# Half-tile score banks, a third maximum bank, and the split of the maximum moved to VectorE

### What does this kernel compute?

```python
q = shape(query_states @ wq, T)          # 32 x 16 heads x 56 x 8
k = shape(key_value_states @ wk, S)      # 32 x 16 heads x 1500 x 8
v = shape(key_value_states @ wv, S)
scores = jnp.einsum('bhtd,bhsd->bhts', q, k) + bias
weights = jax.nn.softmax(scores, axis=-1)
attn = jnp.einsum('bhts,bhsd->bhtd', weights, v)
return attn.reshape(B, T, D) @ wo
```

### What was edited?

Scores: `st_ps` becomes three single banks, each holding half a tile (4 head pairs); the score matmuls, the bias additions and the exponentials go by halves. `max_ps` gets a third bank. The maximum is reduced by VectorE into spare columns of the value accumulator's bank and split there into three bf16 parts by four more VectorE instructions; one bf16 matmul against an identity transposes all three parts, one step later than before; ScalarE makes one copy instead of two, GpSimd's three subtractions go, and one DMA replaces three. The third key projection moves from step 6 to step 7. VectorE's last operations on the output move from step 9 to step 7, and GpSimd scales the reciprocals before the first key split instead of after it.

```diff
+ST_BANKS, MAX_BANKS = 3, 3
-        max_ps = ctx.enter_context(nc.psum_tensor("max_ps", [P, 2, 512], F32))
-        st_ps = ctx.enter_context(nc.psum_tensor("st_ps", [P, 2, 2, 512], F32))
+        max_ps = ctx.enter_context(nc.psum_tensor("max_ps", [P, MAX_BANKS, 512], F32))
+        st_ps = ctx.enter_context(nc.psum_tensor("st_ps", [P, ST_BANKS, 512], F32))
+        nm_ps = pv_ps[:, 512 - 2 * PAIRS:512].rearrange("q (i p) -> q i p", i=2)
...
-                4: ("k", 0, 3), 5: ("k", 1, 3), 6: ("k", 2, 3), M0: ("nmt", 0, 1)}
-        NM, REC_A, REC_B, XH = M0 - 1, 4, 5, 9
+                4: ("k", 0, 3), 5: ("k", 1, 3), 7: ("k", 2, 3), NMT: ("nmt", 0, 1)}
+        NM, REC_A, REC_B, XH = M0 - 1, 4, 5, 7
...
-                wait(pe, s_ex, batch(g, u) * ST + j - 1)
-                for p in range(PAIRS):
-                    mm = nc.tensor.matmul(st_ps[0:K, j % 2, p // 4, (p % 4) * TT:(p % 4 + 1) * TT],
...
-                mm.then_inc(s_st, 1)
+                for h in range(2):
+                    w = 2 * (batch(g, u) * ST + j) + h
+                    wait(pe, s_ex, w - ST_BANKS + 1)
+                    for p in range(4):
+                        mm = nc.tensor.matmul(st_ps[0:K, w % ST_BANKS, p * TT:(p + 1) * TT],
...
+                    mm.then_inc(s_st, 1)
...
-                wait(pe, s_mr, batch(g, u + lag) * CHUNKS + n - 1)
+                wait(pe, s_mr, batch(g, u + lag) * CHUNKS + n - MAX_BANKS + 1)
...
+                        nc.tensor.matmul(misc[0:3 * PAIRS, 0:TT], nm3[:, :, :].rearrange("q i p -> q (i p)"),
+                                         ident_b[:, :], start=True, stop=True).then_inc(s_nt, 1)
...
-                        nc.tensor.transpose(misc[0:PAIRS, 0:TT], nmax[:, :], m.ident[0:TT, 0:TT]).then_inc(s_nt, 1)
...
-                        nc.vector.tensor_reduce(nmax[:, :], m.cmax[:, (u + 1) % 2, :, :].rearrange("q c p -> q p c"),
-                                                AX.X, ALU.max, negate=True).then_inc(s_nm, 1)
+                        nc.vector.tensor_reduce(nm_ps[0:TT, 0, :], m.cmax[:, (u + 1) % 2, :, :].rearrange("q c p -> q p c"),
+                                                AX.X, ALU.max, negate=True).then_inc(s_n0, 1)
+                        dve.wait_ge(s_n0, b + 2)
+                        nc.vector.tensor_copy(nm3[:, 0, :], nm_ps[0:TT, 0, :]).then_inc(s_n1, 1)
+                        dve.wait_ge(s_n1, 2 * b + 3)
+                        nc.vector.tensor_tensor(nm_ps[0:TT, 1, :], nm_ps[0:TT, 0, :], nm3[:, 0, :], ALU.subtract).then_inc(s_n1, 1)
+                        dve.wait_ge(s_n1, 2 * b + 4)
+                        nc.vector.tensor_copy(nm3[:, 1, :], nm_ps[0:TT, 1, :]).then_inc(s_n2, 1)
+                        dve.wait_ge(s_n2, b + 2)
+                        nc.vector.tensor_tensor(nm3[:, 2, :], nm_ps[0:TT, 1, :], nm3[:, 1, :], ALU.subtract).then_inc(s_nm, 1)
...
-                        nc.scalar.activation(e_sb[0:K, j % E_RING, :].rearrange("p (a c) -> p a c", a=2),
-                                             st_ps[0:K, j % 2, :, 0:HALF], ACT.Exp).then_inc(s_ex, 1)
+                            nc.scalar.activation(e_sb[0:K, j % E_RING, h * HALF:(h + 1) * HALF],
+                                                 st_ps[0:K, w % ST_BANKS, 0:HALF], ACT.Exp).then_inc(s_ex, 1)
...
-                            nc.scalar.copy(nmp[:, 0, :], misc[0:PAIRS, 0:TT])
-                            nc.scalar.copy(nm_left[:, :], misc[0:PAIRS, 0:TT]).then_inc(s_nr, 1)
+                        nc.scalar.copy(nmp[:, :], misc[0:3 * PAIRS, 0:TT]).then_inc(s_nr, 1)
...
-                split_k(g, u, 0)
                 if live(g, u - 1):
                     pool.wait_ge(s_rc, 2 * b)
...
+                split_k(g, u, 0)
                 split_k(g, u, 1)
-                if live(g, u + 1):
...
-                    nc.gpsimd.tensor_tensor(nmp[:, 1, :], nm_left[:, :], nmp[:, 0, :],
-                                            ALU.subtract).then_inc(s_np, 1)
...
-                    for i in range(3):
-                        sp.dma_start(m.qst[M_ROW + i:M_ROW + i + 1, (u + 1) % RING, :, :],
-                                     nmp[:, i, :]).then_inc(s_md[(u + 1) % 2], 16)
+                    sp.dma_start(m.qst[M_ROW:AUG, (u + 1) % RING, :, :],
+                                 nmp[:, :]).then_inc(s_md[(u + 1) % 2], 16)
```

More of the change, by code:

```diff
@@ L106, in reduce_scores @@
         return nc.vector.tensor_tensor_reduce(
-            out=m.near_out[:, p % 2, :], in0=src[0:TT, 0:FIRST_CH], in1=m.near_nat[:, p, :],
+            out=m.near_out[:, p % MAX_BANKS, :], in0=src[0:TT, 0:FIRST_CH], in1=m.near_nat[:, p, :],
             scale=1.0, scalar=LOWEST, op0=ALU.add, op1=ALU.max, accum_out=m.cmax[:, r, 0, p:p + 1])
@@ L506, in cross_attention_block @@
         e_sb = sb("e_sb", [P, E_RING, HT])
-        nmax = sb("nmax", [TT, PAIRS])
-        nmp, nm_left = sb("nmp", [PAIRS, 3, TT], BF16), sb("nm_left", [PAIRS, TT])
+        nm3, nmp, ident_b = sb("nm3", [TT, 3, PAIRS], BF16), sb("nmp", [3 * PAIRS, TT], BF16), sb("ident_b", [TT, TT], BF16)
         x_sb, den, rec = sb("x_sb", [P, PIECES * T]), sb("den", [P, PIECES * T]), sb("rec", [P, PIECES * T])
         own, x_own = sb("own", [P, PIECES]), sb("x_own", [P, PIECES * T])
-        max_ps = ctx.enter_context(nc.psum_tensor("max_ps", [P, 2, 512], F32))
-        st_ps = ctx.enter_context(nc.psum_tensor("st_ps", [P, 2, 2, 512], F32))
+        max_ps = ctx.enter_context(nc.psum_tensor("max_ps", [P, MAX_BANKS, 512], F32))
+        st_ps = ctx.enter_context(nc.psum_tensor("st_ps", [P, ST_BANKS, 512], F32))
         pv_ps = ctx.enter_context(nc.psum_tensor("pv_ps", [P, 512], F32))
         misc = ctx.enter_context(nc.psum_tensor("misc", [P, 512], F32))
+        nm_ps = pv_ps[:, 512 - 2 * PAIRS:512].rearrange("q (i p) -> q i p", i=2)
         s_w, s_own = sem("w"), sem("own")
@@ L525, in cross_attention_block @@
         s_kf, s_ve, s_ex, s_xr, s_nr, s_dr = (sem(n) for n in ("kf", "ve", "ex", "xr", "nr", "dr"))
-        s_kr, s_k3, s_np, s_ro = sem("kr"), sem("k3"), sem("np"), sem("ro")
+        s_kr, s_k3, s_ro, s_n0, s_n1, s_n2, s_ib = (sem(n) for n in ("kr", "k3", "ro", "n0", "n1", "n2", "ib"))
         s_nb, s_nm, s_rc, s_xo, s_xh, s_kz = (sem(n) for n in ("nb", "nm", "rc", "xo", "xh", "kz"))
@@ L568, in cross_attention_block @@
         PAIRED = ST // 2
-        HEAD_MISC = {4: ("k", 0, 3), 5: ("k", 1, 3), 6: ("k", 2, 3), M0: ("nmt", 0, 1),
-                     9: ("v", 0, 1), 10: ("v", 1, 1), 11: ("v", 2, 1)}
+        NMT = M0 + 1
+        HEAD_MISC = {4: ("k", 0, 3), 5: ("k", 1, 3), 7: ("k", 2, 3), NMT: ("nmt", 0, 1),
+                     8: ("v", 0, 1), 10: ("v", 1, 1), 11: ("v", 2, 1)}
         MISC = {0: ("v", 0, 1), 1: ("v", 1, 1), 2: ("v", 2, 1), 3: ("den", 0, -1),
-                4: ("k", 0, 3), 5: ("k", 1, 3), 6: ("k", 2, 3), M0: ("nmt", 0, 1)}
-        NM, REC_A, REC_B, XH = M0 - 1, 4, 5, 9
+                4: ("k", 0, 3), 5: ("k", 1, 3), 7: ("k", 2, 3), NMT: ("nmt", 0, 1)}
+        NM, REC_A, REC_B, XH = M0 - 1, 4, 5, 7
         def max_items(g, u, j):
@@ L607, in scores @@
                 if j == 0:
-                    pe.wait_ge(s_md[u % 2], filled(g, u, 2, 48))
-                wait(pe, s_ex, batch(g, u) * ST + j - 1)
+                    pe.wait_ge(s_md[u % 2], filled(g, u, 2, 16))
                 K = st_rows(j)
-                for p in range(PAIRS):
-                    mm = nc.tensor.matmul(st_ps[0:K, j % 2, p // 4, (p % 4) * TT:(p % 4 + 1) * TT],
-                                          m.kst[0:AUG, u % RING, p, j * P:j * P + K],
-                                          m.qst[0:AUG, u % RING, p, :],
-                                          start=True, stop=True)
-                mm.then_inc(s_st, 1)
+                for h in range(2):
[3 more added lines that the diff above has]
+                        mm = nc.tensor.matmul(st_ps[0:K, w % ST_BANKS, p * TT:(p + 1) * TT],
+                                              m.kst[0:AUG, u % RING, 4 * h + p, j * P:j * P + K],
+                                              m.qst[0:AUG, u % RING, 4 * h + p, :],
+                                              start=True, stop=True)
+                    mm.then_inc(s_st, 1)
             def max_chunk(g, u, item):
@@ L627, in max_chunk @@
                     pe.wait_ge(m.s_kl[r], filled(g, u + lag, RING, 96))
-                wait(pe, s_mr, batch(g, u + lag) * CHUNKS + n - 1)
-                max_scores(nc, m, max_ps[:, n % 2, :], r, c, p).then_inc(s_mx, 1)
+                wait(pe, s_mr, batch(g, u + lag) * CHUNKS + n - MAX_BANKS + 1)
+                max_scores(nc, m, max_ps[:, n % MAX_BANKS, :], r, c, p).then_inc(s_mx, 1)
             def value_pair(g, u, t):
                 n = batch(g, u)
-                wait(pe, s_ex, n * ST + t + 2)
+                wait(pe, s_ex, 2 * (n * ST + t + 2))
                 if t == 0:
@@ L663, in iteration @@
                         max_chunk(g, u, chunks[0])
+                    user = misc_user(g, u, j)
```

(65 more changed lines are left out.)

### What did one profiled run look like?

The page is one execution under the profiler, slowest core; times in us unless marked ns, Lnnn a source line. Parts: engine busy times, 40 slices in busy tenths (PEclk is TensorE's granted clock), DMA queues, the critical chain, the costliest instruction groups (busy, mean ns, idle before and its releaser), DMA issues. The chain is left out here.

```text
span 1077.5 us, 25611 instructions
## 1 busy us (share of the span) xinstructions
PE 963.8 (89%) x10410; PEld 653.0 (61%) x10410; DVE 716.9 (67%) x1510; ACT 605.2 (56%) x1071; POOL 410.6 (38%) x418
## 2 busy tenths in 40 slices
PE   6673679999999999999999999999989998799996
PEld 4461256666666666666666666666666666545564
DVE  6654557787788778788777877887877783540014
ACT  2320256666666666667666666666666666352232
POOL 6510635444445555544444555555444400000000
PEclk9855789999999999999999999999999999899999
DMA  8619465656657655565666665555665420300000
GB/s 222 203 17 171 109 205 169 192 175 185 192 167 207 186 179 166 165 191 169 193 192 183 187 189 179 167 165 182 179 184 161 149 66 2 110 0 1 1 9 26
DMA packets 57388, 156.10 MB, mean 145 GB/s; under 512 B 23936, under 2 KB 36152, under 8 KB 54200
## 3 DMA queue, kind: packets, MB, share of 16 engines
q1 hardware_dynamic: 56744, 152.85, 48.3%
q10 hardware_dynamic: 528, 1.63, 0.4%
HBM read 111.63 MB, written 42.63 MB: 143 GB/s over the span
## 5 line engine op out<-in xcount | busy, mean ns | idle before, releaser
L770 ACT ACTIVATE e_sb<-st_ps 128x896 f32<-128x896 f32 (+1 forms) x384 | 354.4, 925 | 150.3 <-DVE st_ps L715 90.5
L109 DVE TENSOR_REDUCE cmax<-max_ps 112x1 f32<-112x512 f32 x512 | 337.5, 683 | 149.3 <-PE max_ps L99 149.2
L99 PE MATMUL max_ps<-kst,qst 111*112 111x512 bf16 x760 | 282.9, 400 | 37.1 <-PEq L118 13.9
L612 PEld LDWEIGHTS st_ps<-qst,kst 114*128 114x128 bf16 (+1 forms) x3072 | 191.6, 101 | 85.4 <-issue 41.8
L822 POOL TENSOR_TENSOR kpart<-k_left,kpart 128x500 bf16<-128x500 f32 x90 | 102.5, 1139 | 353.0 <-ACT k_left L788 348.4
L612 PE MATMUL st_ps<-qst,kst 114*128 114x112 bf16 (+1 forms) x3072 | 215.5, 213 | 16.4 <-DMA qst<-nmp 16.2
L106 DVE CUSTOM_DVE_ANT_0 near_out<-max_ps,near_nat 112x476 bf16<-112x476 f32 x248 | 153.9, 649 | 26.2 <-PE max_ps L99 26.2
L99 PEld LDWEIGHTS max_ps<-kst,qst 111*112 111x112 bf16 x760 | 92.0, 129 | 106.4 <-DVE cmax L109 38.9
L642 PE MATMUL pv_ps<-e_sb,vals 128*32 128x168 f32 (+1 forms) x3072 | 150.5, 314 | 0.3 <-ACT e_sb L770 0.3
L642 PEld LDWEIGHTS pv_ps<-e_sb,vals 128*32 128x32 f32 (+1 forms) x3072 | 80.6, 109 | 47.3 <-issue 34.5
L686 PEld LDWEIGHTS misc<-wv,ctxt 128*128 128x128 f32 (+1 forms) x768 | 98.2, 191 | 15.3 <-ACT vals L755 11.8
(11 more groups left out here) (127 smaller groups left out, 919.4 us busy)
## 6 DMA issues: line engine op xcount, KB each, us to landing
kst<-kparts SPq DMA_DIRECT2D x192, 375.0 KB, 6.1
kparts<-kpart SPq DMA_DIRECT2D x90, 375.0 KB, 2.8
ctxt<-in_ctxT SPq DMA_DIRECT2D x32, 750.0 KB, 7.2
qst<-qslots SPq DMA_DIRECT2D x192, 28.0 KB, 6.2
qslots<-qst SPq DMA_DIRECT2D x4, 672.0 KB, 10.2
kparts<-kst SPq DMA_DIRECT2D x6, 375.0 KB, 3.5
h<-in_h SPq DMA_DIRECT2D x2, 1024.0 KB, 7.9
qst<-nmp SPq DMA_DIRECT2D x96, 1.8 KB
```

The lines of the kernel that those rows point to most:

```text
L99: return nc.tensor.matmul(dst[0:TT, 0:hi - lo], m.qst[0:M_ROW, r, p, :], m.kst[0:M_ROW, r, p, lo:hi], start=True, stop=True)
L109: return nc.vector.tensor_reduce(m.cmax[:, r, c, p:p + 1], src[0:TT, 0:BOUND[c + 1] - BOUND[c]], AX.X, ALU.max)
L612: mm = nc.tensor.matmul(st_ps[0:K, j % 2, p // 4, (p % 4) * TT:(p % 4 + 1) * TT], m.kst[0:AUG, u % RING, p, j * P:j * P + K], m.qst[0:AUG, ...
L770: nc.scalar.activation(e_sb[0:K, j % E_RING, :].rearrange("p (a c) -> p a c", a=2), st_ps[0:K, j % 2, :, 0:HALF], ACT.Exp).then_inc(s_ex, 1)
```

### How long did it take before?

| | before |
|---|---|
| median of three, us | 1080.6 (1078.82 to 1082.87) |
| profiled execution, us | 1079.25 |
| its span, us | 1077.5 |
| mean granted clock of TensorE, share of full | 0.956 |
| PE / PEld busy, us of the span | 963.8 / 653.0 |
| DVE / ACT / POOL busy, us of the span | 716.9 / 605.2 / 410.6 |
| 430 to 730 us: PE / DVE / ACT / POOL busy, us of 300 | 285.5 / 237.7 / 202.1 / 150.2 |
| 430 to 730 us: granted clock, DMA share | 1.00, 0.60 |

### What did the forecast say?

TensorE's order was taken to bound the kernel, so time could come only from its waits: 2.25 us saved less 0.8 and 0.35 us, net 1.1 us an iteration, times 32 is 35 us, giving 1045 us, range 1020 to 1074 us.

### Did it help?

Faster: a run takes 1.5% less time than it did.

| | before | after |
|---|---|---|
| median, us | 1080.3 | 1066.0 |
| range of the runs, us | 1078.8 to 1082.9 | 1059.2 to 1073.1 |
| ratio to before, 95% interval | | 0.9848 (0.9812 to 0.9884) |
| profiled execution and its span, us | 1079.25, 1077.5 | 1073.1, 1071.3 |
| first to last score matmul, us | 139.8 to 912.5 | 142.2 to 905.2 |

The account below looks back on a forecast made before the run.

Parts of the forecast that it names:

- its sum: Loop, per iteration: three waits save 2.25 us; VectorE's added work costs 0.8 us and ScalarE's 0.35 us; net 1.1 us.
- a tile's exponential: ScalarE: half a tile costs an estimated 0.54 us, adding 0.15 us a step, 1.8 us an iteration; 0.35 us shows.
- its way to a slower kernel: Scores wait 0.15 us a step for the earlier exponential, VectorE's chain delays maxima: 2.8 us added, about 1098 us; slower 0.10.
- The three savings: TensorE's waits for a maximum bank, third key projection and first scores save 1.0, 0.75 and 0.5 us an iteration.
- the third key projection's wait for ScalarE's copies: TensorE waits 9.3 us for copies out of the single bank, 0.75 us an iteration; one step more removes nearly all.
- the scores' wait of 6.0 us for the maximum's DMA: A sequence's first scores, 0.5 us an iteration: without GpSimd and with one DMA it ends over a microsecond earlier; wait goes.
- the maximum chunks' wait for reductions: Weight loads wait 13.0 + 11.4 us, 2.0 us an iteration; a third bank saves half, 1.0 us.
- The VectorE chain: Four more dependent small VectorE instructions cost 0.7 us, split bias additions about 0.2 us; 0.8 us an iteration shows.

### Why was the prediction right in direction and wrong in size?

The forecast was 1045 us, faster; measured were 1066.0 us, faster. The range of 1020 to 1074 us holds it, but the gain is 14 us where 35 were counted.

The main cause is the order on GpSimd. The change puts the scaling of the reciprocals ahead of the first key split, so the splits wait for VectorE's second reciprocal at the end of step 5, the key stack and the queries behind it on the DMA queue are loaded late, and TensorE waits up to 2.3 us in every second iteration for the first maximum chunk of a sequence. With the first split put ahead of the scaling again and nothing else changed, the kernel took 1053.8 us instead of 1066.0 us, and TensorE's matmuls waited 0.9 us for these queries between 130 and 850 us instead of 16.7 us; in the kernel before they waited 1.1 us. This is the step of the prediction that failed: its sum listed the waits that go and the work that VectorE and ScalarE take on, and had no term for this chain, though the diff shows the move. It followed what each engine does and not what a moved wait holds up behind it.

The second cause is the half banks. The prediction took a tile's exponential to be dearer by 0.15 us when made in halves, 1.8 us an iteration, and let 0.35 us of that show. The halves' records are 556 ns long, near the 540 ns estimated, but they overlap: ScalarE is busy 0.98 us a tile against 0.927 us before, 0.06 us more. The price lay elsewhere: with three half banks the second half of a step's scores needs the first half exponential of the step before, and at two places of an iteration that exponential stands behind two copies of a projected key, 0.58 us each, so TensorE waits 0.6 us twice. The prediction had a wait for the earlier exponential only as its way to a slower kernel, 0.15 us in every step; it is two waits of 0.6 us an iteration, and it belonged in the sum. With the split first and these copies made after the first half exponential of the next step, the kernel took 1037.3 us, 16.5 us or 0.51 us an iteration less again.

The differences lie in the loop over the sequences: from the first to the last score matmul the profiled executions took 772.7 us before, 763.0 us with the change, 747.0 us with the first split put ahead, and 732.3 us with the later copies too.

The two causes cover each other. The later copies alone gave 3.6 us, not clear of the noise, since the wait for the queries grew from 16.7 to 31.7 us between 130 and 850 us; with the split first they gave 16.5 us.

The three savings were named rightly. In 300 us the third key projection's wait for ScalarE's copies fell from 9.3 us to at most 2.0 us, the scores' wait of 6.0 us for the maximum's DMA left the list, and the maximum chunks' wait for reductions fell from 24.4 to 4.1 us, where half had been counted. The DMA of the maximum was to gain by the removal of GpSimd and by one issue in place of three. The second gives nearly all: where no chunk waits ahead of it the issue starts 2.70 us after the reduction, against 2.93 us before, and takes 0.79 us instead of 2.06 us. No run put the place of the projection or the path of the maximum back alone, so what these two are worth in time is not shown.

Taking away the third maximum bank takes away the gain: the changed kernel with two maximum banks took 1080.3 us, 0.9971 of the kernel before (0.9943 to 1.0000), and 1066.0 us with three. The 1.0 us an iteration that the sum gave to that bank, 32 us in 32 iterations, came out as 14.3 us. With two banks TensorE's matmuls waited 2.7 us for the queries between 130 and 850 us and with three 16.7 us, so most of what is missing went into that wait; their wait for the exponentials did not grow (30.1 and 24.8 us). With both causes mended, 43 us are saved in all, 1.34 us an iteration, where the prediction had 1.1 us net. A fourth half bank in place of the third maximum bank took 1073.1 us, and with the first split ahead 1080.3 us against 1053.8 us, so the trade of banks in the change was the right way round.

The VectorE chain was sized well in work: five instructions take 1.0 us in place of one of 0.18 us, where 0.7 us more had been counted. How much of it shows in the time, 0.8 us an iteration in the sum, no run separates.

At the start of a sequence, where VectorE adds the bias, the halves helped: with VectorE busy 237.7 of 300 us before the change, ScalarE's waits for the bias additions fell from 34.0 to 24.9 us in 300 us. The Trainium skill, Perfetto Trace Analysis, section Optimizing Scalar/DVE Operations, says that breaking up instructions may let work be completed sooner where ScalarE or VectorE is not saturated but causes bubbles on other engines; the trace agrees there. At the key copies the halves in three banks gave TensorE new waits. With four half banks the weight loads of the scores waited 13.4 us for the exponentials between 130 and 850 us instead of 50.1 us, so these waits come from the number of banks and not from the halving.

### What carries over to other kernels?

When a diff reorders one engine's program, follow every result behind the moved wait, across DMAs, to its next reader: a chain that is longer than an iteration can bind though its engine is half idle. A wait that vanishes from one list is a gain only if nothing else binds within the same iteration; where two causes hide each other, undo them singly and together. With fewer buffers between two engines, look at what else stands in the queue ahead of the release, not at the mean share of busy time.

### What did the runs show of the hardware?

A GpSimd key split that meets VectorE's product of two SBUF tensors takes longer. The timeline of the changed kernel, 400 to 426 us:

```profile
...
400.40 1.84 POOL L841 TENSOR_TENSOR kpart<-k_left,kpart 128x500 bf16<-128x500 f32 x1
...
400.80 0.44 DVE L727 TENSOR_TENSOR x_own<-x_sb,rec 128x280 f32<-128x280 f32 x1
...
402.32 1.13 POOL L844 TENSOR_TENSOR k_left<-k_left,kpart 128x500 f32<-128x500 f32 x1
...
```

The same split without that neighbour takes 1.14 us; here it lost 0.70 us, more than the 0.44 us of the product, and the product lost nothing that shows. The next GpSimd instruction starts as much later, 1.92 us from start to start against 1.22 us for the one after it (402.32 to 403.54). The Trainium skill, SBUF — State Buffer, section SBUF: two separate sides, says that a VectorE operation with two SBUF inputs and a GpSimd operation that reads SBUF exclude each other for a whole instruction, whichever starts first going first. The trace agrees that they contend; but GpSimd's record starts 0.40 us earlier here and is still the one that is lengthened. In the kernel with the first split put ahead of the scaling the product starts up to 0.1 us before such a split, which then takes 1.40 us; in the kernel before it starts 1.0 us into one, which keeps its 1.14 us.

An exponential made in two halves costs ScalarE less than the records suggest. The halves' records of 556 ns add up to 1.11 us a tile, but they overlap: in 300 us, 274 of them keep ScalarE busy for 134.6 us, 0.98 us a tile, against 0.927 us for the whole. So the second instruction adds about 0.06 us of busy time, and not the 0.185 us that the lengths of the records would give (2 x 556 - 927).
